# Filler transposes between the first twelve products of the experts and of the second attention, on eight cores

## The chip, the cores and the metric

The kernel runs on one Trainium2 chip, as one program on all 8 of its NeuronCores (cores 0 to 3 are one die, 4 to 7 the other). The metric is the device time in microseconds of the slowest core. A profile is one execution of the program; it gives every core's span, from its first to its last instruction, and the clock that TensorE was granted, as a share of 2.4 GHz.

## The reference

Two transformer layers with modulated normalization, on hidden states of 2 x 512 tokens x 512 columns. The first layer has an attention with two kinds of keys (grouped heads and latent heads, 32 heads of 128) and a mixture of three experts; the second has a causal attention with 32 query heads on 8 groups and a gated MLP.

```python
mod = (_silu(L0_c) @ L0_wmod).reshape(L0_c.shape[0], 6, 1, -1)
sa, ca, ga, sb, cb, gb = ...
h = _layernorm(x, axis=-1) * (1 + ca) + sa
x = x + ga * _L0_attn_ref(h, ...)          # grouped attention + latent attention
h = _layernorm(x, axis=-1) * (1 + cb) + sb
x = x + gb * _L0_ffn_ref(h, ...)           # three experts, two picked
...
h = _layernorm(x, axis=-1) * (1 + ca) + sa
x = x + ga * _L1_attn_ref(h, ...)          # causal attention, 32 heads on 8 groups
h = _layernorm(x, axis=-1) * (1 + cb) + sb
x = x + gb * _L1_ffn_ref(h, ...)           # silu(gate) * up, then down
```

The experts compute `pre = h @ w1 + b1` for three experts, a tanh, gelu or silu of it, and `act @ w2 + b2`; a softmax gate picks two experts of a batch by its first token.

## The kernel before

Four cores work on each of the two batches. Every core computes the first attention and the experts for all 512 tokens of its batch (four tiles of 128 rows), and the second attention and the MLP for its own 128 tokens. The cores don't speak to each other. The stages follow one another: the first attention (`latent_attention`), the experts (`experts`), the second attention (`own_attention`) and the MLP (`gated_mlp`).

Each matrix product is made of three matmuls (`mm3`, lines 65 to 67): both factors are split into a high and a low part, and high x low, low x high and high x high are added in one PSUM bank. In this text "a product" is one call of `mm3`. ScalarE makes the high parts, VectorE or GpSimd the low ones. Weights come by DMA from SyncE into a ring of six slots and are split on the way.

The order of the work is written out by hand, engine by engine, with semaphores between them; there is no scheduler. TensorE's own list is what the change touches:

- At the start of the experts it issues 20 filler transposes (`keep_busy`, line 121: the identity, transposed into a PSUM bank that nobody reads), and then `pre_first`: the first three of expert 0's four column tiles, chunk of 128 rows by chunk, so 4 x 3 = 12 products of the form 128x512. Each chunk waits for its weights' low part (`split_done`) and for the low part of the normalized rows (`norm.lo_done`). The gating product into `ps_gate` follows.
- At the start of the second attention it issues 20 filler transposes into `ps_acc`, and then `project_first`: the first keys, values and queries (`first_items`), four chunks of each, in an order of 12 that is written out as pairs of item and chunk. `ps_acc` is next written by `out_product`, whose first product starts the bank anew.
- The first attention begins in the same way, with 16 filler transposes and then first products that wait for their weights.

The second attention then runs over 8 groups of four heads. In each group TensorE projects queries, keys and values, transposes values (line 1873) and probabilities (line 1938), computes scores, the weighted values and the output products.

Of the kernel before, what the change touches and what calls it, by code (L numbers as in the profile page):

```python
# [61 lines left out]
def mm3(pe, out, a, b, start, stop):  # L62

    (ah, al), (bh, bl) = a, b
    pe.matmul(out, ah, bl, start=start, stop=False, skip_group_check=True)  # L65
    pe.matmul(out, al, bh, start=False, stop=False, skip_group_check=True)  # L66
    return pe.matmul(out, ah, bh, start=False, stop=stop, skip_group_check=True)  # L67
# [43 lines left out]
def wait(eng, sem, n):  # L111

    if n > 0:
        eng.wait_ge(sem, n)  # L114

def keep_busy(pe, bank, ident, times):

    for _ in range(times):  # L120
        pe.transpose(bank[:, 0:P], ident[:], ident[:])

class Norm:
# [111 lines left out]
def latent_attention(nc, outer, a, ident, modT, gates, hT, acc, x, ps_wide, ring, norm, next_norm, prefetch):  # L236
# [99 lines left out]
    with Scope(nc, "a0") as sc:  # L336
# [621 lines left out]
        def _(pe):  # L958
# [137 lines left out]
            def fill(t):  # L1096

                wait(pe, bank_free, use["wo", HEADS - 1, 0])
                keep_busy(pe, bank_of(("wo", HEADS - 1, 0)), ident, 8)
# [7 lines left out]
            norm.rows_tensor(pe)  # L1107
            pe.wait_ge(silu_done, 2)
            keep_busy(pe, ps_x[:, 0], ident, 16)
            project_first()  # L1110
            for s in range(FIRST_STEP, 0):
# [33 lines left out]
def experts(nc, outer, a, ident, modT, gates, hT, x, ps_wide, ring, raw_in, norm, next_norm, prefetch):  # L1145
# [5 lines left out]
    with Scope(nc, "moe", outer) as sc:  # L1151
# [21 lines left out]
        ps_gate = sc.ps("ps_gate", [P, 512])  # L1173
# [24 lines left out]
        FIRST = 3  # L1198

        def pre_bank(m):  # L1200

            return ps_out[:, m] if m < FIRST else ps_pre[:, m % 3]
# [7 lines left out]
        with nc.Block() as block:  # L1210

            @block.sync
            def _(sp):
                sp.dma_start(gw[:, :, 0:E], a["L0_ffn_gate_w"][0:D].rearrange("(c p) e -> p c e", p=P)).then_inc(gw_in, 16)
                small = [(vision[:], a["vision"], table_in), (ones[:], a["ones"], table_in), (first[:], a["first"], table_in),
                         (gw_ratio[:], a["L0_ffn_gate_w"][D].partition_broadcast(P), small_in),
                         (gb[:], a["L0_ffn_gate_b"].partition_broadcast(P), small_in), (b1[:], a["L0_ffn_b1"], small_in),
                         (b2[0:E], a["L0_ffn_b2"], small_in)]
                for n, (e, m, c) in enumerate(pieces):
                    if n < NC:  # L1220
                        continue
                    wait(sp, split_done, n - RAW + 1)
                    sp.dma_start(raw[:, n % RAW, :], a["L0_ffn_w2" if m else "L0_ffn_w1"][e, c * P:(c + 1) * P, :]).then_inc(
                        raw_in[n % RAW], 16)
                    if n == RAW - 1:
                        sp.wait_ge(b2_clear, 1)
                        for to, source, loaded in small:
                            sp.dma_start(to, source).then_inc(loaded, 16)
                sp.wait_ge(split_done, len(pieces))
                prefetch(sp)  # L1230
# [189 lines left out]
            @block.tensor  # L1420
            def _(pe):
                def pre(e, tiles=range(FT)):
                    for f in tiles:
                        m = e * FT + f
                        if m >= 2 * FIRST:
                            pe.wait_ge(a_lo, m - 2)
                        for c in range(NC):
                            if f == 0:
                                pe.wait_ge(split_done, piece_n[e, 0, c] + 1)
                            last = mm3(pe, pre_bank(m), w1[:, e % 2, c, f * P:(f + 1) * P], hT[:, c, :], c == 0, c == NC - 1)  # L1430
                        last.then_inc(pre_done, 1)

                def pre_first():

                    for c in range(NC):
                        pe.wait_ge(split_done, c + 1)
                        pe.wait_ge(norm.lo_done, c + 1)
                        for f in range(FIRST):
                            last = mm3(pe, pre_bank(f), w1[:, 0, c, f * P:(f + 1) * P], hT[:, c, :], c == 0, c == NC - 1)
                            if c == NC - 1:  # L1440
                                last.then_inc(pre_done, 1)

                def out(e, tiles=range(TB)):
                    pe.wait_ge(split_done, piece_n[e, 1, NC - 1] + 1)
                    pe.wait_ge(a_lo, (e + 1) * FT)
                    for t in tiles:
                        n = output_n[e, t]
                        wait(pe, added, n - 2)
                        for f in range(FT):
                            last = mm3(pe, ps_out[:, n % 3], aT[:, e, f, t * P:(t + 1) * P], w2[:, e % 2, f, :], f == 0,  # L1450
                                       f == FT - 1)
                        last.then_inc(out_done, 1)

                def biases():
                    pe.wait_ge(b2_lo, 1)
                    pe.wait_ge(wT_lo, 1)
                    for t in range(TB):
                        n = output_n["b2", t]
                        wait(pe, added, n - 2)
                        mm3(pe, ps_out[:, n % 3], wT[:, t * P:(t + 1) * P], b2_split[:, :], True, True).then_inc(out_done, 1)  # L1460

                keep_busy(pe, ps_out[:, 0], ident, 20)
                pre_first()
                pe.wait_ge(gw_lo, 1)
                for c in range(NC):
                    last = mm3(pe, ps_gate[0:4], gw_split[:, c, :], hT[:, c, :], c == 0, c == NC - 1)
                last.then_inc(rows_done, 1)
                pe.wait_ge(abs_done, NC)
                pre(0, range(FIRST, FT))
                pe.wait_ge(table_in, 16 * 3)  # L1470
                pe.wait_ge(part_done, NC)
                pe.matmul(ps_misc[:, 0:2 * NC], ones[:], abs_sums[:].rearrange("p s c -> p (s c)"), start=True,
                          stop=True).then_inc(sums_done, 1)
                pe.wait_ge(rows_copied, 1)
                for t in range(TB):
                    last = pe.transpose(gate_cols[:, t, :], logit_rows[:, t * P:(t + 1) * P], ident[0:4, 0:4])
                last.then_inc(logits_done, 1)
                pre(1, range(1))
                pe.wait_ge(exp_done, 1)

                pe.matmul(ps_misc[:, 64:64 + E], first[:], expd[:, 0], start=True, stop=True).then_inc(one_done, 1)
                pre(1, range(1, FT))
                pre(2, range(1))
                pe.wait_ge(weighed, 1 + E)
                for t in range(TB):
                    last = pe.transpose(ps_misc[0:4, t * P:(t + 1) * P], weight[:, t, :], ident[:])
                last.then_inc(turned_w, 1)
                pre(2, range(1, FT))
                biases()
                for e in range(E):  # L1490
                    out(e)
                next_norm.rows_tensor(pe)
# [29 lines left out]
def own_attention(nc, outer, a, ident, modT, gates, hT, acc, x, ps_wide, ring, raw_in, norm, next_norm, x_own, wide_weights, w_in,  # L1522
# [17 lines left out]
    with Scope(nc, "a1", outer) as sc:  # L1540
# [16 lines left out]
        ps_acc = sc.ps("ps_acc", [P, 512])  # L1557
# [9 lines left out]
        def bank_of(item):  # L1567
            return ps_x[:, (use[item] - 1) % BANKS, :]
# [29 lines left out]
        with nc.Block() as block:  # L1598
# [263 lines left out]
            def _(pe):  # L1862
# [23 lines left out]

                def project_first():

                    for n, c in ((0, 0), (1, 0), (0, 1), (1, 1), (2, 0), (0, 2), (1, 2), (2, 1), (0, 3), (1, 3), (2, 2), (2, 3)):
                        kind, g = first_items[n]  # L1890
                        pe.wait_ge(split_done, piece_n["v" if kind == "vT" else kind, 0, c if kind == "q" else 0] + 1)
                        if kind == "q":
                            pe.wait_ge(own_lo, c + 1)
                            left, right = hT_own[:, c, :], wq[:, c, :]
                        else:
                            pe.wait_ge(norm.lo_done, c + 1)
                            left, right = (wk if kind == "k" else wv)[:, 0, c, :], hT[:, c, :]
                        last = mm3(pe, bank_of(first_items[n]), left, right, c == 0, c == NC - 1)
                        if c == NC - 1:
                            last.then_inc(proj_done, 1)  # L1900
# [395 lines left out]
```

## Time and profile before

| | us |
|---|---|
| two runs of the kernel | 1085.09 and 1164.62 |
| their median | 1124.85 |
| the profiled execution, whole | 1084.32 |
| its span, slowest core (5) | 1082.4 |
| the span of its fastest core (2) | 1070.1 |
| TensorE busy on core 5 | 1045.8 |

The times of an engine's instructions come from the profiled execution, from the first instruction of the core in question. On core 5 the first attention takes about 780 us, the experts from 781 to 869, the second attention from 874 to 1045, and the MLP the rest.

### The profile page before, as it was taken

To read this page: it belongs to the slowest core of one execution; us is meant where nothing else is said; L and a number is where in the kernel's file an instruction comes from. 1 tells how busy PE (TensorE), PEld (TensorE's weight loads), DVE (VectorE), ACT (ScalarE), POOL (GpSimd) and SP (SyncE) were. 2 spreads that over 40 slices of the span, in tenths; PEclk is the share of its full clock that TensorE was granted. 3 is DMA by queue.
4 is the path that set the end of the run, shared out by engine and by line. 5 is a ranking of instruction groups with operands and counts; after the bars stand their busy time and mean duration, and the time that the engine had idled before them with its cause. 6 is when DMAs were issued, how large, how long until landed. Compare 5 with 4: busy or idle time off the path is not lost. (4 is left out here: it accounts for less than half of the span.)

```text
span 1082.4 us, 17224 instructions; the slowest of 8 cores (1070.1 to 1082.4 us)
## 1 busy us (share of the span) xinstructions
PE 1045.8 (97%) x5359; PEld 883.7 (82%) x5359; DVE 669.0 (62%) x1660; ACT 740.8 (68%) x1686; POOL 643.4 (59%) x514
## 2 busy tenths in 40 slices
PE   7989999999999999999999999999899998999987
PEld 4868888888888888888888888888677876888876
DVE  5666657767675775766677566656663245454467
ACT  5888858867776876787687688667483156656564
POOL 3677646755854774675577377546276247757543
PEclk9999999999999999999999999999987877888887
DMA  8222313313131331323222121120251235554463
GB/s 248 61 58 56 112 31 102 104 48 88 54 104 40 93 108 44 94 59 93 65 78 60 44 70 53 49 69 1 49 144 58 59 92 152 144 139 134 113 191 101
DMA packets 77921, 93.68 MB, mean 87 GB/s; under 512 B 5924, under 2 KB 42916, under 8 KB 77832
## 3 DMA queue, kind: packets, MB, share of 16 engines
q1 hardware_dynamic: 77686, 92.51, 30.6%
q8 instruction: 45, 0.74, 0.3%
q14 instruction: 44, 0.36, 0.1%
q10 hardware_dynamic: 146, 0.07, 0.0%
HBM read 92.04 MB, written 0.26 MB: 85 GB/s over the span
## 5 line engine op out<-in xcount | busy, mean ns | idle before, releaser
L556 POOL TENSOR_TENSOR a_rope<-a_rope,a_sin 128x512 f32<-128x512 f32 x70 | 90.7, 1296 | 233.9 <-ACT a_rope L614 233.9
L637 ACT ACTIVATE a_prob<-a_prob,a_neg 128x384 f32<-128x384 f32 (+3 forms) x256 | 141.1, 554 | 31.6 <-DVE a_neg L830 30.5
L830 DVE CUSTOM_DVE_ANT_0 a_prob<-wide_ps_wide,a_mask 128x384 f32<-128x384 f32 (+3 forms) x256 | 115.2, 484 | 27.7 <-PE wide_ps_wide L67 25.8
L857 DVE TENSOR_TENSOR a_pT_lo<-a_ps_t,a_pT_hi 128x384 fp32r<-128x384 f32 (+1 forms) x192 | 111.0, 592 | 18.8 <-ACT a_pT_hi L646 16.1
L65 PE MATMUL a_ps_x<-a_wo_lo,a_oT_hi 128*128 128x512 f32 (+1 forms) x260 | 107.2, 412 | 1.5 <-issue 1.0
L874 DVE SCALAR_TENSOR_TENSOR all_acc<-a_ps_x,a_inv,all_acc 128x512 f32<-128x512 f32 x116 | 86.7, 748 | 31.2 <-issue 29.1
L646 ACT ACTIVATE a_pT_hi<-a_ps_t 128x384 fp32r<-128x384 f32 (+1 forms) x192 | 92.2, 515 | 14.4 <-PE a_ps_t L1055 13.2
L67 PE MATMUL a_ps_x<-a_wo_hi,a_oT_hi 128*128 128x512 f32 (+1 forms) x260 | 101.3, 390 | 0.0
L66 PE MATMUL a_ps_x<-a_wo_hi,a_oT_lo 128*128 128x512 f32 (+1 forms) x260 | 100.7, 387 | 0.0
L544 POOL TENSOR_TENSOR a_wo_lo<-wide_ring,a_wo_hi 128x512 fp32r<-128x512 f32 x65 | 84.9, 1306 | 24.0 <-ACT a_wo_hi L603 24.0
L559 POOL TENSOR_TENSOR a_rope<-a_rope 128x512 f32<-128x512 f32 x70 | 91.8, 1312 | 10.4 <-POOL a_rope L556 0.4
L1055 PE MATMUL a_ps_t<-all_ident,a_prob 128*128 128x128 f32 x640 | 93.6, 274 | 3.2 <-DVE a_pT_lo L857 2.6
L1055 PEld LDWEIGHTS a_ps_t<-all_ident,a_prob 128*128 128x128 f32 x640 | 74.6, 140 | 18.6 <-issue 5.5
L755 DVE TENSOR_TENSOR a_rope<-a_ps_x,a_cos 128x512 f32<-128x512 f32 x69 | 47.6, 689 | 61.6 <-ACT a_rope L614 61.6
L850 DVE TENSOR_TENSOR a_oT_lo<-wide_ps_wide,a_oT_hi 128x512 fp32r<-128x512 f32 x64 | 44.1, 688 | 52.7 <-ACT a_oT_hi L655 52.7
L65 PE MATMUL wide_ps_wide<-a_keysT_lo,a_qT_hi 128*128 128x256 f32 (+2 forms) x224 | 74.8, 334 | 1.5 <-POOL a_keysT_lo L565 1.5
L67 PE MATMUL wide_ps_wide<-a_keysT_hi,a_qT_hi 128*128 128x256 f32 (+2 forms) x224 | 74.1, 331 | 0.0
L66 PE MATMUL wide_ps_wide<-a_keysT_hi,a_qT_lo 128*128 128x256 f32 (+2 forms) x224 | 74.0, 330 | 0.0
L655 ACT ACTIVATE a_oT_hi<-wide_ps_wide 128x512 fp32r<-128x512 f32 x64 | 37.8, 591 | 46.4 <-PE wide_ps_wide L67 46.0
L664 ACT ACTIVATE a_prob<-a_prob,a_ratio 128x128 f32<-128x128 f32 (+3 forms) x128 | 61.5, 556 | 5.4 <-DVE a_ratio_sum L844 5.1
L65 PEld LDWEIGHTS a_ps_x<-a_wo_lo,a_oT_hi 128*128 128x128 f32 x260 | 49.2, 189 | 13.2 <-DVE a_rope L755 3.1
L565 POOL TENSOR_TENSOR a_keysT_lo<-a_rope,a_keysT_hi 128x512 fp32r<-128x512 f32 x39 | 50.3, 1290 | 14.1 <-ACT a_keysT_hi L626 14.1
(429 smaller groups left out, 3190.8 us busy)
## 6 DMA issues: line engine op xcount, KB each, us to landing
wide_ring<-in_L_attn_w_q SPq DMA_DIRECT2D x64, 256.0 KB, 4.2
wide_ring<-in_L_attn_w_o SPq DMA_DIRECT2D x64, 256.0 KB, 2.7
all_x<-in_L_wmod SPq DMA_DIRECT2D x10, 1024.0 KB, 6.9
wide_ring<-in_L_attn_w_lv SPq DMA_DIRECT2D x32, 256.0 KB, 2.7
wide_ring<-in_L_attn_w_lo SPq DMA_DIRECT2D x32, 256.0 KB, 2.7
wide_ring<-in_L_ffn_w SPq DMA_DIRECT2D x24, 256.0 KB, 3.1
wide_ring<-in_L_attn_w_v SPq DMA_DIRECT2D x16, 256.0 KB, 3.2
wide_ring<-in_L_attn_w_k SPq DMA_DIRECT2D x16, 256.0 KB, 3.7
```

What stands on the lines that cost most here:

```text
L65: pe.matmul(out, ah, bl, start=start, stop=False, skip_group_check=True)
L66: pe.matmul(out, al, bh, start=False, stop=False, skip_group_check=True)
L67: return pe.matmul(out, ah, bh, start=False, stop=stop, skip_group_check=True)
L544: pool.tensor_tensor(lo, raw_of(piece), hi.bitcast(F32), ALU.subtract).then_inc(split_done, 1)
L556: pool.tensor_tensor(swapped[:, n % 2], swapped[:, n % 2], k["sin"][:], ALU.mult).then_inc(sin_done, 1)
L559: pool.tensor_tensor(turned[:, n % 2], turned[:, n % 2], swapped[:, n % 2], ALU.add).then_inc(rot_done, 1)
L637: act.activation(row, row, ACT.Exp, bias=neg[:, u % 2, i:i + 1], scale=-1.0, accum_out=total[:, u % 4, i:i + 1]).then_inc(exp_done, 1)
L646: act.activation(pT.hi[:, part], ps_t[:, (3 * u + pc) % 2, 0:part.stop - part.start], ACT.Copy).then_inc(pT_hi, 1)
L830: dve.tensor_tensor_reduce(prob[:, u % 2, SCORE_AT[i]:SCORE_AT[i] + (i + 1) * P], ps_s[:, bank, at:at + (i + 1) * P], k["mask"][:, S - (i ...
L857: dve.tensor_tensor(pT.lo[:, part], ps_t[:, (3 * u + pc) % 2, 0:part.stop - part.start], pT.hi[:, part].bitcast(F32), ALU.subtract).then_i ...
L874: dve.scalar_tensor_tensor(total_to[:, t, :], bank_of(item), inv[:, h % 4, t:t + 1], total_to[:, t, :], ALU.mult, ALU.add).then_inc(bank_f ...
L1055: last = pe.transpose(ps_t[:, n % 2, at:at + P], prob[:, u % 2, SCORE_AT[i] + j * P:SCORE_AT[i] + (j + 1) * P], ident[:])
```

## The change

A function `gentle(n)` gives a number of filler transposes that falls by one with every three steps: 4 - n // 3, and none below zero. In the experts each of the first twelve products is followed by that many (n from 0 to 11), written into `ps_gate`. In the second attention each of the twelve, except the first, is preceded by that many (n from 3 to 13), written into `ps_acc`. That is 4+4+4+3+3+3+2+2+2+1+1+1 = 30 and 3+3+3+2+2+2+1+1+1+0+0 = 18 transposes.

```diff
+def gentle(n):
+
+    return max(4 - n // 3, 0)
...
                             last = mm3(pe, pre_bank(f), w1[:, 0, c, f * P:(f + 1) * P], hT[:, c, :], c == 0, c == NC - 1)
                             if c == NC - 1:
                                 last.then_inc(pre_done, 1)
+                            keep_busy(pe, ps_gate, ident, gentle(FIRST * c + f))
...
-                    for n, c in ((0, 0), (1, 0), (0, 1), (1, 1), (2, 0), (0, 2), (1, 2), (2, 1), (0, 3), (1, 3), (2, 2), (2, 3)):
+                    turns = ((0, 0), (1, 0), (0, 1), (1, 1), (2, 0), (0, 2), (1, 2), (2, 1), (0, 3), (1, 3), (2, 2), (2, 3))
+                    for place, (n, c) in enumerate(turns):
                         kind, g = first_items[n]
+                        if place:
+                            keep_busy(pe, ps_acc, ident, gentle(place + 2))
                         pe.wait_ge(split_done, piece_n["v" if kind == "vT" else kind, 0, c if kind == "q" else 0] + 1)
```

TensorE at the start of the experts, as a piece of the difference (`moe_ps_out` holds the first three column tiles, `moe_ps_gate` is the bank that takes the transposes, `all_ident` the identity):

```order
 L121 MATMUL moe_ps_out<-all_ident 128x128 x20
 L65 MATMUL moe_ps_out<-wide_hT_lo,moe_w_hi 128x512
 L66 MATMUL moe_ps_out<-wide_hT_hi,moe_w_lo 128x512
 L67 MATMUL moe_ps_out<-wide_hT_hi,moe_w_hi 128x512
+L121 MATMUL moe_ps_gate<-all_ident 128x128 x4
```

Four transposes now stand behind the first product; the other eleven products are followed in the same way, by the numbers above.

TensorE at the start of the second attention, before (`a_ps_x` are the banks of the projections, `a_wk` and `a_wv` the weights of keys and values):

```order
L121 MATMUL a_ps_acc<-all_ident 128x128 x20
L65 MATMUL a_ps_x<-wide_hT_lo,a_wk_hi 128x512
L66 MATMUL a_ps_x<-wide_hT_hi,a_wk_lo 128x512
L67 MATMUL a_ps_x<-wide_hT_hi,a_wk_hi 128x512
L65 MATMUL a_ps_x<-wide_hT_lo,a_wv_hi 128x512
```

And after the change, at the same place:

```order
L121 MATMUL a_ps_acc<-all_ident 128x128 x20
L65 MATMUL a_ps_x<-wide_hT_lo,a_wk_hi 128x512
L66 MATMUL a_ps_x<-wide_hT_hi,a_wk_lo 128x512
L67 MATMUL a_ps_x<-wide_hT_hi,a_wk_hi 128x512
L121 MATMUL a_ps_acc<-all_ident 128x128 x3
L65 MATMUL a_ps_x<-wide_hT_lo,a_wv_hi 128x512
```

Three transposes now stand between the first product of the keys and the first of the values. No row of another engine moves.

## Rows read from the trace of the kernel before

**Rows 1.** Spans and mean granted clock of two of the cores.
```profile
core 3: 1072.3 us, clock 0.968
...
core 5: 1082.4 us, clock 0.946
```

**Rows 2.** Page, TensorE's granted clock in 40 slices of 27 us, core 5.
```profile
PEclk9999999999999999999999999999987877888887
```

**Rows 3.** Timeline of TensorE, core 5, experts' start: start us, us, line, operation.
```profile
781.28 2.38 PE L121 MATMUL moe_ps_out<-all_ident 128*128 128x128 f32 x20 [1.09 <-PEq L95]
783.61 0.47 PE L65 MATMUL moe_ps_out<-wide_hT_lo,moe_w_hi 128*128 128x512 f32 x1
783.91 0.40 PE L66 MATMUL moe_ps_out<-wide_hT_hi,moe_w_lo 128*128 128x512 f32 x1
...
787.79 0.41 PE L65 MATMUL moe_ps_out<-wide_hT_lo,moe_w_hi 128*128 128x512 f32 x1
...
788.28 0.43 PE L67 MATMUL moe_ps_out<-wide_hT_hi,moe_w_hi 128*128 128x512 f32 x1
...
794.85 0.43 PE L65 MATMUL moe_ps_gate<-wide_hT_lo,moe_gw_split_hi 128*4 128x512 f32 x1
```

**Rows 4.** Windows, core 5: stretch, us, busy by engine, PEclk, DMA share, GB/s.
```profile
789.00:830.00 41.00, 40.87 (x160) 31.55 (x160) 23.63 (x67) 28.62 (x49) 35.41 (x27) 0.81 0.40 116
...
830.00:834.00 4.00, 4.00 (x12) 3.19 (x11) 0.18 (x1) 0.00 (x0) 0.11 (x1) 0.56 0.00 0
834.00:868.00 34.00, 34.00 (x130) 28.30 (x130) 11.06 (x22) 5.47 (x10) 6.26 (x5) 0.81 0.19 47
...
877.00:890.00 13.00, 13.00 (x54) 10.65 (x52) 5.54 (x11) 8.54 (x19) 6.60 (x7) 0.81 0.62 148
```

**Rows 5.** Windows of single microseconds, three of core 3, then two of core 0.
```profile
788.00:789.00 1.00, 1.00 (x6) 0.83 (x5) 0.68 (x2) 1.00 (x5) 0.65 (x1) 0.87 0.27 31
951.00:952.00 1.00, 1.00 (x9) 0.96 (x9) 0.75 (x3) 0.72 (x3) 0.00 (x0) 0.90 0.01 2
952.00:953.00 1.00, 1.00 (x6) 0.84 (x5) 1.00 (x3) 1.00 (x3) 0.00 (x0) 1.00 0.00 0
...
951.00:952.00 1.00, 1.00 (x10) 1.00 (x9) 0.67 (x4) 0.71 (x3) 0.00 (x0) 0.81 0.21 80
1045.00:1046.00 1.00, 0.68 (x6) 0.61 (x6) 0.58 (x2) 0.16 (x2) 0.00 (x0) 0.88 0.00 0
```

**Rows 6.** First attention's start, core 5: timeline of TensorE, then one window.
```profile
16.17 0.50 PE L65 MATMUL a_ps_x<-wide_hT_lo,a_wo_hi 128*128 128x512 f32 x1 [0.22 <-DVE wide_hT_lo L198]
...
18.38 0.50 PE L65 MATMUL a_ps_t<-wide_hT_lo,a_wq_hi 128*128 128x512 f32 x1 [0.57 <-POOL a_wq_lo L544]
...
20.07 0.50 PE L65 MATMUL a_ps_t<-wide_hT_lo,a_wk_hi 128*128 128x512 f32 x1 [0.72 <-POOL a_wk_lo L544]
...
20.00:29.00 9.00, 8.80 (x36) 6.68 (x37) 3.99 (x9) 5.46 (x11) 3.77 (x5) 1.00 0.83 257
```

**Rows 7.** Timeline of TensorE, line 1873: two of core 5, then two of core 3.
```profile
913.26 0.72 PE L1873 MATMUL a_ps_x<-all_ident,a_misc 128*128 128x128 f32 x4
...
1029.02 0.71 PE L1873 MATMUL a_ps_x<-all_ident,a_misc 128*128 128x128 f32 x4
...
1001.86 0.62 PE L1873 MATMUL a_ps_x<-all_ident,a_misc 128*128 128x128 f32 x4
...
1018.72 0.62 PE L1873 MATMUL a_ps_x<-all_ident,a_misc 128*128 128x128 f32 x4
```

**Rows 8.** Timeline of TensorE, core 5: four transposes between two products at full clock.
```profile
30.44 0.60 PE L981 MATMUL a_ps_x<-all_ident,a_misc 128*128 128x128 f32 x4
30.80 0.49 PE L65 MATMUL wide_ps_wide<-a_wlv_lo,wide_hT_hi 128*128 128x512 f32 x1
31.12 0.39 PE L66 MATMUL wide_ps_wide<-a_wlv_hi,wide_hT_lo 128*128 128x512 f32 x1
```

**Rows 9.** Chain of waits that ended last, core 5: its longest link.
```profile
1046.72 18.84 DMA mlp_wd<-in_L_ffn_W_down
```

## The prediction

> **What bounds the kernel now.** I read the cores' spans first. The slowest core, 5, spans 1082.4 us at a mean granted clock of 0.946; core 3 of the same program ends 10.1 us sooner at 0.968 [rows 1]. So the granted clock tells the cores apart, and the next view is the page's row of TensorE's clock in 40 slices: it is full for 29 slices, to about 785 us, and 0.7 to 0.8 of full from there nearly to the end [rows 2]. TensorE is busy all of that time, so each tenth of clock is time. The timeline of core 5 shows the fall itself. Twenty filler transposes end, the first expert's products start at 783.61 with nothing between them, and for 17 matmuls from 783.91 to 787.79 one starts every 0.228 us; 25 matmuls from 788.28 to 794.85 take 0.263 us each [rows 3]. The windows give the granted clock of these stretches as 0.81 of 2.4 GHz, between the two levels of 1.2 and 2.4, with TensorE busy in nearly all of 789 to 830, all of 834 to 868 and all of 877 to 890 [rows 4].
>
> How long the clock stays down is told by two cores. Core 3 falls within 788 to 789 and is back at 1.00 by 952; core 0 is still at 0.81 then, though its TensorE does the same work, and rises only within 1045 to 1046 [rows 5]. Core 3's clock was down for about 163 us (951.5 - 788.3). If core 0's was down for as long after its last cause, that cause lies at 1045.5 - 163 = 882, an estimate: some 6 us after the second attention's first products, where a clock that is low already shows no second fall. So I read two causes, the two places that the change touches, of which core 3 was spared the second. What the engine did before each is alike: transposes and lulls, then products without a gap. Where the first attention begins, the products also come after transposes, but with idle gaps of 0.57 and 0.72 us between them in the first 4 us, and close up later; there the clock stays at 1.00 [rows 6]. After 952, core 3 does its dense products at 1.00 to the end of that attention.
>
> What comes behind cannot eat a gain: the last link of the chain is a DMA of 18.84 us, issued when the second attention has ended [rows 9]; it moves with that end.
>
> **What the change adds.** 30 transposes in the experts (4, 4, 4, 3, 3, 3, 2, 2, 2, 1, 1, 1, one lot behind each product of three matmuls) and 18 in the second attention (3, 3, 3, 2, 2, 2, 1, 1, 1 ahead of the second to the tenth product, none ahead of the last two). They add no wait, no DMA and no work on another engine; they write a bank that nothing reads before a later product overwrites it. They stand in TensorE's own queue, and behind them stand the products of the same lot, for which ScalarE and VectorE wait.
>
> Cost of one: the 20 in a row take 783.61 - 781.28 = 2.33 us, 0.117 us each [rows 3]. A lot between products: four start at 30.44 and the next product at 30.80, whose second matmul starts 0.32 later rather than 0.228, so 0.36 + 0.09 = 0.45 us, 0.113 each [rows 8]. A lot of one has the same 0.09 for a single transpose, at most 0.2 us. I take 0.117: 30 x 0.117 = 3.5 us and 18 x 0.117 = 2.1 us, 5.6 together; the six lots of one add at most 6 x 0.08 = 0.5 and a clock of 0.81 in the second place 0.3, so the upper bound is 6.4. The lower bound is not zero: TensorE has no gap in the first twelve products of either place [rows 3, 4] that could take them in, nor in the stretches behind. I take 5.6 as fully on the path.
>
> **What the change may remove.** If the clock does not fall at 788, the matmuls of 789 to 830 and 834 to 868 run at 0.228 instead of 0.263, 13.3% less: (41 + 34) x 0.133 = 10.0 us. If it is not down in the second attention either, 877 to 890 gives 13 x 0.133 = 1.7 us. The groups of heads behind it can be read off directly: on core 5 the transposes of line 1873 that stand once in each of the six groups from 913.26 to 1029.02 are 115.76 / 6 = 19.29 us apart; on core 3 at full clock they come after 1018.72 - 1001.86 = 16.86 us [rows 7]. That is 2.43 us a group and 14.6 for six. Between 890 and 912 TensorE waits on other engines and I count nothing; nor behind 1029, where core 3 needs 53.6 us to its end, and core 5 53.4. The most that can go is 10.0 + 1.7 + 14.6 = 26.3 us.
>
> Whether it goes is the open term, and the trace of before has no row with such a mixture of products and transposes at either place. Its two ends are 0 and 26.3 us. The nearest row is the start of the first attention [rows 6]: from 16.17 to 20.07 three products of some 0.7 us stand in 3.9 us, and from 20 to 29 TensorE is busy for 8.80 of 9 us, at 1.00. In the changed experts the first product with its four transposes takes 0.68 + 0.47 us, the last with one 0.68 + 0.12 to 0.2, so products fill 60% of the first steps and 80 to 85% of the last. That is about as loose at the start as the row, and it tightens more slowly. I take the end of 26.3 us, as the nearest row has it.
>
> **The sum**, for the profiled execution: 1084.3 us (1.9 us around a span of 1082.4), + 5.6 - 26.3 = 1063.6 us. The two runs shown are 1085.09 and 1164.62, with a median of 1124.85; the profiled execution agrees with the lower within 0.1%, and my number is for runs like it, a ratio of 0.981. A measurement of this kernel can tell about 2%, 22 us, from no change.
>
> **Rivals.**
> A. The clock falls all the same, only later, because the products run without gaps once the twelve are done, and both places pay for transposes that buy nothing: 1084.3 + 5.6 = 1089.9 us, slower. For it: cores 0, 3 and 5 all fall at 788 [rows 3, 5], so the experts' fall is no matter of one core's luck, and their products have no gap from there to 830 [rows 4]. Against it: the first attention closes up nearly as fully after its gaps, and stays at 1.00 [rows 6]. It decides if the granted clock of the experts' 800 to 825 is 0.81 again. By the rule alone this rival's time would hold.
>
> B. One of the places is cured and the other not. The first alone: 1084.3 + 5.6 - 10.0 = 1079.9. The second alone: the clock is then low from 788 to 952 as on core 3, and the four last groups are gained, some 4 x 2.43 = 9.7: 1080.2. The slowest core sets the time, so one pair of cores that still falls is enough. For it: core 3 escapes the second fall and not the first [rows 5], so the two places are not equally hard, and the second has the shorter ramp, 18 transposes.
>
> C. The first fall goes, but a new one comes at full clock at a step that the change leaves as it is. Between 830 and 834 the clock of core 5 is down to 0.56 on the mean, behind the bias products, where the experts' output products begin [rows 4]. Falling there, at about 838, it stays low to 838 + 163 = 1001. Of the experts 41 x 0.133 = 5.5 us are kept, of the groups one and a half, 3.6: 1084.3 + 5.6 - 9.1 = 1080.8. Against it: core 3, which took the step to 0.81, shows no second fall from there.
>
> **Chances.** The forecast, both falls gone, 0.42; A 0.25; B 0.18; C 0.15. The forecast's own range is 1063.6 with 0.5 to 0.8 us more for the lots of one, and 4 us either way for what the stretches 890 to 912 and behind 1029 do: 1059 to 1069. B and C lie at 1080 to 1081, A at 1090 to 1091. The range that leaves out under 2 in 10 is 1058 to 1091. Faster by over 2% means below 1062.6: the better part of the forecast's own range, under half of 0.42, so 0.20. Slower by over 2% means above 1106, which only costs beyond A's bound would give: 0.04. The rest, 0.76, is within 2%.
>
> **What would show it.** Right: in the changed kernel's profile the granted clock is 1.00 in the experts on every core (nines past the 29th slice), their matmuls start 0.228 us apart throughout, line 1873's transposes come every 16.9 us, and line 121 counts 48 more. In the experts the gating product, the first after the twelve, comes 3.5 us later behind the first product than before. Wrong: a granted clock of 0.81 anywhere from 790 to 1045 on the slowest core. If it is low throughout, A holds; low to 952 only, or from 882 only, B; from some 838, C. If the clock is full and the time still above 1070, the removed time was not on the path, and the step that failed is the one that counts all of TensorE's seconds as the program's.

## The result and the profile after

The changed kernel takes 1066.73 us (median of 11 runs, 1065.23 to 1081.37), the kernel before on the same chip 1085.03 (median of 10). The medians differ by 18.3 us, or 1.7%; the ratio of comparable executions is 0.9866, with a 95% interval of 0.982 to 0.9912, so a gain that is clear of the noise but less than the 2% that count as a difference here. The prediction was 1063.6, a ratio of 0.981. Executions of 1087 us and more, in most of which the cores of one die stand lower than the others, occur with most kernels here; the counts below leave them out unless they say "all".

The profiled execution of the changed kernel takes 1065.23 us. First the spans and mean granted clocks of three of its cores:

```profile
core 0: 1063.2 us, clock 0.993
...
core 5: 1062.1 us, clock 0.988
...
core 7: 1063.4 us, clock 0.990
```

Core 5 stood at 0.946 and 1082.4 before [rows 1]. The page's row of the granted clock answers to [rows 2]:

```profile
PEclk9999999999999999999999999999999999999998
```

The sevens and eights behind the 29th slice are gone. The windows of core 5 say the same of the stretches that the prediction priced (the columns of [rows 4]):

```profile
789.00:830.00 41.00, 39.86 (x183) 30.24 (x182) 25.60 (x67) 28.57 (x50) 33.71 (x26) 0.99 0.43 117
834.00:868.00 34.00, 32.05 (x145) 25.80 (x144) 13.13 (x29) 6.89 (x12) 6.30 (x5) 1.00 0.18 47
877.00:890.00 13.00, 12.91 (x65) 9.93 (x63) 6.13 (x16) 7.57 (x17) 8.04 (x7) 1.00 0.42 118
```

The reader looks at the seventh figure, the granted clock, and at the first count: 183 matmuls start in the 41 us that held 160 before, 15 of them transposes of the change. TensorE is no longer busy all the time: it is idle for 1.1 us of the first stretch and 1.95 of the second, where it was idle for 0.1 in both together before. Between the two, from 830 to 834, core 5's clock is still low for a moment (0.71 on the mean, 0.56 before). Core 5's timeline of TensorE gives the landmarks that the time can be divided at:

```profile
783.76 0.47 PE L65 MATMUL moe_ps_out<-wide_hT_lo,moe_w_hi 128*128 128x512 f32 x1
784.07 0.40 PE L66 MATMUL moe_ps_out<-wide_hT_hi,moe_w_lo 128*128 128x512 f32 x1
784.30 0.39 PE L67 MATMUL moe_ps_out<-wide_hT_hi,moe_w_hi 128*128 128x512 f32 x1
784.54 0.60 PE L121 MATMUL moe_ps_gate<-all_ident 128*128 128x128 f32 x4
...
795.40 0.47 PE L65 MATMUL moe_ps_gate<-wide_hT_lo,moe_gw_split_hi 128*4 128x512 f32 x1
...
871.12 0.47 PE L65 MATMUL a_ps_x<-wide_hT_lo,a_wk_hi 128*128 128x512 f32 x1
...
905.70 0.62 PE L1879 MATMUL a_ps_x<-all_ident,a_misc 128*128 128x128 f32 x4
...
1006.83 0.62 PE L1879 MATMUL a_ps_x<-all_ident,a_misc 128*128 128x128 f32 x4
...
1010.33 2.40 PE L1947 MATMUL wide_ps_wide<-all_ident,a_prob 128*128 128x128 f32 x10 [2.88 <-DVE a_prob L1796]
```

Line 1873 of before is now line 1879. The difference of core 5, before against after, between the same instructions:

| stretch | before | after | difference | predicted |
|---|---|---|---|---|
| experts' first product to the second attention's first | 783.61 to 876.91: 93.30 | 783.76 to 871.12: 87.36 | -5.94 | -10.0 + 3.5 = -6.5 |
| from there to the transposes of [rows 7] | to 913.26: 36.35 | to 905.70: 34.58 | -1.77 | -1.7 + 2.1 = +0.4 |
| six groups of heads | to 1029.02: 115.76 | to 1006.83: 101.13 | -14.63 | -14.6 |
| from there to the span's end | to 1082.4: 53.4 | to 1062.1: 55.3 | +1.9 | 0 |

The rows add up to -20.4 on core 5, whose experts begin 0.15 us later. The slowest core is now 7, 1.3 us behind it.

The prediction had also named the gating product, the first after the twelve, as a sign: it should come 3.5 us later behind the experts' first product. [rows 3] end with the fourth product of the gate; the first stands here:

```profile
792.49 0.43 PE L65 MATMUL moe_ps_gate<-wide_hT_lo,moe_gw_split_hi 128*4 128x512 f32 x1
```

That is 8.88 us behind the first product, and 11.64 (795.40) after the change: 2.8 us later, with a part of the way before run at 0.81. Estimated from the spacings of 0.263 and 0.228 us, that part hides 0.6 us, and 3.4 is left for the 30 transposes.

Where the last row comes from begins in the last line of the fence on core 5: TensorE waits 2.88 us for VectorE's `a_prob`, where it waited 0.24 before. VectorE is late because two pairs of its own instructions take longer. Here are these pairs and GpSimd's work beside them, before and after, on core 5:

```profile
1024.78 3.81 POOL L1622 TENSOR_TENSOR a_wo_lo<-wide_ring,a_wo_hi 128x512 fp32r<-128x512 f32 x3
1028.04 0.95 DVE L1790 TENSOR_SCALAR a_prob<-a_prob,a_inv 128x384 f32<-128x384 f32 x2
1029.16 0.75 DVE L1790 TENSOR_SCALAR a_prob<-a_prob,a_inv 128x512 f32<-128x512 f32 x2
...
1004.19 3.81 POOL L1628 TENSOR_TENSOR a_wo_lo<-wide_ring,a_wo_hi 128x512 fp32r<-128x512 f32 x3
1006.15 2.26 DVE L1796 TENSOR_SCALAR a_prob<-a_prob,a_inv 128x384 f32<-128x384 f32 x2
1008.52 1.76 DVE L1796 TENSOR_SCALAR a_prob<-a_prob,a_inv 128x512 f32<-128x512 f32 x2
1008.74 2.66 POOL L1634 TENSOR_TENSOR wide_hT_lo<-all_x,wide_hT_hi 128x512 fp32r<-128x512 f32 x2 [0.74 <-ACT wide_hT_hi L1682]
```

Before, GpSimd was done 0.55 us into the first pair, and the two pairs took 1.70 us; after, it works beside most of both, and they take 4.02. On core 7 after the change the second pair meets no work of GpSimd and takes 0.75. So TensorE, faster now, brings VectorE's pairs to a moment when GpSimd is still at its splits; that the two engines hinder each other is what these rows suggest, and no run separates it. Core 2 before the change, at full clock in this stretch, had the same wait of 2.88 us. After the pause the clock of core 5 is at 0.50 (1.2 GHz) from 1010 to 1013, and the work from there to the next transposes takes 7.16 us, where it took 6.63 at 0.81 before. So the MLP's first product comes 20.6 us after the last landmark (1027.45) instead of 17.9 (1046.94), and the MLP itself gives 0.8 of that back.

### The profile page after: what moved, and what is told of

The parts are those of the page before. It is cut to its first block and busy times, and to the rows that moved or that the text cites. A ratio compares the mean times of both kernels' runs of the same rounds, so it can differ in the third digit from the quotient of the medians.

```text
span 1063.4 us, 17320 instructions; the slowest of 8 cores (1058.4 to 1063.4 us)
## 1 busy us (share of the span) xinstructions
PE 1021.7 (96%) x5407; PEld 859.2 (81%) x5407; DVE 671.0 (63%) x1660; ACT 740.1 (70%) x1686; POOL 644.3 (61%) x514
```

## The experiments

Each of the four groups of runs was made on another chip, and the kernel before ran with it. The record has no number for the chip of the result itself, called the first here, so it may be one of the other four. The chips differ in what the kernel before does on them, so this table stands ahead of the single runs. A "fall" is a drop of the granted clock from 1.00 to 0.81, and a "ramp" is the graded lot of transposes of one place. The two cores of a pair (0 and 1, 2 and 3, 4 and 5, 6 and 7) rise and fall together; "down" counts pairs whose mean granted clock is under 0.975 in an execution, as one fall of 158 to 165 us leaves it (0.96), and "twice" those under 0.955. (On the first chip the profiled execution is counted beside the 11.)

| chip, kernel | median us, all (executions) | executions under 1087 us | pairs down | of them twice |
|---|---|---|---|---|
| first, after | 1066.73 (11) | 12 | 3 of 48 | 0 |
| second, before | 1060.62 (31) | 29 | 7 of 116 | 0 |
| third, before | 1076.39 (19) | 15 | 22 of 60 | 0 |
| third, after again | 1081.9 (10) | 10 | 12 of 40 | 0 |
| fourth, before | 1084.64 (17) | 14 | 55 of 56 | 29 |
| fourth, experts alone | 1079.09 (12) | 10 | 29 of 40 | 0 |
| fifth, before | 1084.26 (17) | 14 | 56 of 56 | 35 |
| fifth, second attention alone | 1080.89 (12) | 9 | 36 of 36 | 3 |
| fifth, after again | 1084.31 (8) | 4 | 9 of 16 | 0 |

### On the second chip: what the transposes cost where the clock stays up

Four kernels. The experts' transposes alone, and the second attention's alone (each diff against the changed kernel):

```diff
-                        if place:
-                            keep_busy(pe, ps_acc, ident, gentle(place + 2))
```

```diff
-                            keep_busy(pe, ps_gate, ident, gentle(FIRST * c + f))
```

> Only the experts keep their 30 transposes; the second attention begins as before the change. Two causes (my theory: each place has a fall of its own): the clock is 1.00 through the experts and falls some 5 us after the second attention's first product, near 878, and stays at 0.81 to its end: 1066.7 - 2.1 + 1.7 + 14.6 = about 1081 us. One cause (rival: the fall in the second attention only follows from the first, the clock being low already when its products begin): the clock stays at 1.00 there too, 1066.7 - 2.1 = about 1065 us.

> Only the second attention keeps its 18 transposes; the experts begin as before. Two causes: the clock falls at 788 as before, stays low for some 163 us to about 952 and is 1.00 from there: the experts' 10.0 us come back, 1.7 us of the first products and two of the six groups, 4.9 us, and 3.4 us of transposes go: 1066.7 + 10.0 + 1.7 + 4.9 - 3.4 = about 1080 us. If the second ramp does nothing when the clock is already low, the clock rises only near 1045: about 1090 us on at least one pair of cores.

The same 48 transposes in a block ahead of each place, so that the step to dense products stays:

```diff
-                keep_busy(pe, ps_out[:, 0], ident, 20)
+                keep_busy(pe, ps_out[:, 0], ident, 50)
...
-                keep_busy(pe, ps_acc[:], ident, 20)
+                keep_busy(pe, ps_acc[:], ident, 38)
```

with both lots between the products left out.

> The same 48 transposes, but all of them ahead: 50 instead of 20 before the experts' first product and 38 instead of 20 before the second attention's, none between the products. Theory (the products must not close up at once): both falls are back, 1085.0 + 5.6 = about 1090 us. Rival (a longer run of filler ahead is enough, the place between the products does not matter): the clock stays at 1.00, about 1067 us.

The lots reversed, few first and many last:

```diff
-                            keep_busy(pe, ps_gate, ident, gentle(FIRST * c + f))
+                            keep_busy(pe, ps_gate, ident, 1 + (FIRST * c + f) // 3)
...
-                            keep_busy(pe, ps_acc, ident, gentle(place + 2))
+                            keep_busy(pe, ps_acc, ident, place // 3)
```

> The same 48 transposes between the same twelve products in the opposite order: 1, 1, 1, 2, 2, 2, 3, 3, 3, 4, 4, 4 in the experts and 0, 0, 1, 1, 1, 2, 2, 2, 3, 3, 3 in the second attention, so that the load is highest first and grows looser, and closes up at once behind the twelfth. If the growth in steps is what counts: the falls are back, about 1090 us (1081 if only one is). If any loosening of the first 8 us does: about 1067 us.

Measured: the experts alone 1063.44 us, ratio 1.0023 (1.0012 to 1.0035); the second attention alone 1063.16, 1.0004 (0.9967 to 1.0041); the block 1064.88, 1.004 (1.0029 to 1.005); reversed 1065.98, 1.0054 (1.0043 to 1.0065). The expected falls failed to come, because the kernel before has hardly any here: 23 of its 31 executions have every core above 0.98, with a median of 1060.13. In executions with all cores above 0.98 the experts' transposes cost 2.9 us (1063.03) and the second attention's 2.4 (1062.49). This is the price without the benefit: 5.3 us for both, against the 5.6 of the prediction. The four runs decide nothing on which form holds the clock. (In the one profile of the block, at 1080.99 us, cores 0 and 1 do fall at 878, behind its second lot.) The full-clock time of the kernel before, which the prediction made 1084.3 - 26.3 = 1058.0, is 1060.1.

### On the third chip: a fall at a place that the change does not touch

The changed kernel and the first three variants once more.

> The changed kernel itself once more, beside the kernel before on one chip. Where the kernel before shows the two falls here (1085 us), the change should read about 1067 us, a ratio near 0.983. Where the kernel before keeps its clock (1060 us, as in the four runs just made), my theory that the gain is nothing but the two falls gives the bare cost of the 48 transposes: 1060.1 + 5.3 = about 1065.5 us, a ratio of 1.005. A rival that lets the ramp gain something besides (fewer waits behind the first products) would give 1060 us or less.

> Experts' ramp alone. If the kernel before falls twice on this chip: two causes give about 1081 us with the clock low from some 878 on, one cause gives 1065 us. If the kernel before keeps its clock: 1060.1 + 2.9 = 1063 us either way.

> Second attention's ramp alone. If the kernel before falls twice on this chip: low from 788 to some 952 and full behind, about 1080 us; if the second ramp is idle under a low clock, 1088 to 1090 us. If the kernel before keeps its clock: 1060.1 + 2.4 = 1062.5 us.

> All 48 transposes ahead of the first products. If the kernel before falls twice on this chip: my theory gives both falls again, about 1090 us; the rival, by which a longer run of filler is enough, 1067 us. If the kernel before keeps its clock: 1060.1 + 4.3 = 1064.4 us.

Measured: the changed kernel 1081.9 us, ratio 1.0053 (0.9875 to 1.023); the experts alone 1081.34, 1.011 (0.9827 to 1.0393); the second attention alone 1078.21, 0.9959 (0.9831 to 1.0087); the block 1082.87, 1.0144 (0.986 to 1.0428). None is told apart from the kernel before, which itself changes between 1060.5 and 1076 here, a case that none of the four expectations has. Windows of core 2 of the changed kernel show why:

```profile
60.00:70.00 10.00, 7.96 (x45) 6.67 (x46) 5.97 (x15) 7.30 (x20) 7.99 (x7) 1.00 0.24 71
75.00:230.00 155.00, 154.91 (x736) 135.17 (x735) 92.02 (x239) 108.71 (x257) 94.36 (x76) 0.81 0.26 73
787.00:788.00 1.00, 1.00 (x6) 0.75 (x6) 0.94 (x3) 0.09 (x1) 0.00 (x0) 1.00 0.00 0
788.00:789.00 1.00, 1.00 (x9) 0.76 (x7) 0.97 (x2) 0.20 (x1) 0.00 (x0) 1.00 0.00 0
```

The clock falls at 73.8, in the first attention, stays at 0.81 for 158 us, and never again. Core 2's timeline of TensorE shows what stood ahead:

```profile
66.38 0.39 PE L67 MATMUL a_ps_x<-wide_hT_hi,a_wq_hi 128*128 128x512 f32 x1
68.26 0.41 PE L65 MATMUL wide_ps_wide<-a_keysT_lo,a_qT_hi 128*128 128x384 f32 x1 [1.49 <-POOL a_keysT_lo L570]
68.51 0.34 PE L66 MATMUL wide_ps_wide<-a_keysT_hi,a_qT_lo 128*128 128x384 f32 x1
```

A pause of 1.49 us, then products without a gap, and 5.5 us later the fall: much the sequence that [rows 3] show at the experts, where core 5 falls at 788.0, 4.4 us behind the first product. All four profiles of this chip have it on one or two pairs, at 73.3 to 74.7, whatever stands at the experts and the second attention. In executions with all cores above 0.98 the changed kernel takes 1065.66 and 1066.01, the kernel before 1060.45 and 1060.56: again 5.3 us for the transposes.

### On the fourth chip: the experts alone, and a third ramp

Here the kernel before takes 1084.64 us, as on the first chip, and half of its pairs are down twice. The experts alone:

> Only the experts' 30 transposes, on another chip. Theory (each ramp keeps off the fall of its own place): where the kernel before falls at 788 and 882 on this chip (1085), the fall of the experts goes and that of the second attention stays: 1085 - 10.0 - 1.7 + 3.5, and so 1077 to 1082 as the prediction had it for one place cured. Rival (the first fall brings the second, so that curing the first is enough): 1085 - 26.3 + 3.5 = about 1063. Rival (a fall only moves to the next pause): 1085 to 1090. Where the kernel before falls at 73 to 75 us on this chip (1076), the theory expects the same falls in e1, 1076 + 3.5 = about 1080; where it keeps its clock (1060), 1063.5.

Measured 1079.09 us (12 executions), ratio 0.9965 (0.9942 to 0.9987). Windows of core 4, with the clock as seventh figure:

```profile
789.00:830.00 41.00, 39.85 (x181) 30.10 (x180) 24.92 (x65) 27.69 (x46) 34.22 (x27) 0.99 0.38 110
834.00:868.00 34.00, 31.73 (x144) 25.40 (x143) 12.72 (x28) 6.91 (x13) 6.29 (x5) 1.00 0.18 47
882.00:890.00 8.00, 7.84 (x37) 6.31 (x34) 4.93 (x16) 6.44 (x17) 5.06 (x4) 0.81 0.35 108
1000.00:1030.00 30.00, 29.76 (x149) 26.05 (x149) 16.46 (x41) 17.69 (x42) 15.10 (x12) 0.81 0.55 167
```

The experts run at full clock, and the second attention falls, here within 877 to 878, on six of the eight cores (876.4 to 877.4) and for 163 us. So the second fall exists by itself, as the prediction had inferred from the late rise of core 0 [rows 5] without being able to see it, and the first does not bring it. The rivals of one cure for both (about 1063) and of a fall that only moves (1085 to 1090) are out. No pair is down twice any more.

The third ramp, in the changed kernel, at the pause of the first attention:

```diff
+                if u == PAUSE:
+                    pe.wait_ge(o_lo, u - 2)
+                    keep_busy(pe, ps_o, ident, 14)
                 if not latent:
                     ready(("q", h, 0))
...
+                    if u == PAUSE:
+                        keep_busy(pe, ps_o, ident, gentle(3 * (place // 2)))
...
+                    if (h, t) == (0, 0):
+                        keep_busy(pe, ps_o, ident, 2)
```

> The change plus a third ramp at a place that it doesn't touch: in the first attention, before the scores of the second head, where TensorE stands idle for 1.49 us until 68.26 (core 2 of the changed kernel's second profile) and the granted clock fell from 1.00 to 0.81 at 73.8, for 158.4 us, on two of the pairs of cores. 14 transposes go into the pause, 18 between the six products behind it: 2.1 us on the path at 0.117 each, 2.1 to 2.4 with what of the 14 does not fit the pause. Theory (a fall belongs to a step in TensorE's load behind a pause, and which place falls differs between chips): where the kernel before falls at 73 to 75 us on this chip, f1 does not, so its cores stand at a mean granted clock of 0.98 or more and the time is 1066 + 2.3 = about 1068 in nearly all executions, where the changed kernel had 1082 in eight of ten. Rival (the falls of the first attention come with the load of the whole chip or its state, not with that step): the clock falls within some us of 74 on as many pairs as in the kernel before, time 1066 + 2.3 + 16 = about 1084. Where the kernel before falls at 788 and 882 on this chip (1085), both theories expect 1068 to 1070 of f1; where it keeps its clock (1060), 1068.

Measured 1102.11 us, median of 7: 1080.47, 1084.3 and five above 1088, so neither 1068 nor 1070. Two things went otherwise than written. Neither profile of this chip has a fall at 73, that of the experts alone included, so the question of the first attention was not put. And the 14 transposes did not fill the pause: their own wait, for `o_lo`, came late (core 1's timeline of TensorE),

```profile
67.12 0.39 PE L67 MATMUL a_ps_x<-wide_hT_hi,a_wq_hi 128*128 128x512 f32 x1
68.70 1.75 PE L121 MATMUL wide_ps_wide<-all_ident 128*128 128x128 f32 x14 [1.18 <-DVE a_oT_lo L856]
70.20 0.42 PE L65 MATMUL wide_ps_wide<-a_keysT_lo,a_qT_hi 128*128 128x384 f32 x1
```

so a pause of 1.18 us stays and the transposes stand behind it, on the path. What the run did show it was not made for: inside the second attention's ramp, which it shares with the changed kernel, cores 0, 1, 6 and 7 fell at 879.7 to 880.2; on core 0 this is the seventh of the twelve products.

### On the fifth chip: the second attention alone, and the change once more

> Only the second attention's 18 transposes, on another chip. On the chip of the run before this one the kernel before had 1084.6, and the experts' 30 transposes alone took away the fall at 788 on all eight cores and left that of the second attention on six (876 to 878). Theory (each ramp keeps off the fall of its own place): where the kernel before falls at 788 and again in the second attention on this chip (1083 to 1086), all or nearly all cores fall at 788 for 158 to 164 us and none falls a second time: 1085 - 14.6 + 2.4 to 1085 - 9 + 2.4, so 1073 to 1079. Rival (the second attention's ramp is inside the first fall and does nothing to the second): 1085 + 2.4 = about 1087. Rival (a fall only moves on): 1085 to 1090. Where the kernel before falls at 73 to 75 us on this chip (1076), the theory expects the same falls, 1076 + 2.4 = about 1078; where it keeps its clock (1060), 1062.5.

Measured 1080.89 us (all 12; the nine under 1087 have a median of 1077.84), ratio 0.996 (0.9935 to 0.9984). Windows of core 4:

```profile
787.00:788.00 1.00, 1.00 (x6) 0.83 (x5) 0.35 (x3) 1.00 (x5) 0.23 (x1) 0.86 0.47 54
788.00:789.00 1.00, 1.00 (x6) 0.82 (x5) 0.85 (x3) 1.00 (x5) 0.00 (x0) 0.81 0.85 239
...
950.00:951.00 1.00, 1.00 (x6) 0.86 (x5) 0.99 (x5) 1.00 (x5) 0.00 (x0) 0.81 0.77 234
951.00:952.00 1.00, 1.00 (x10) 1.00 (x9) 0.68 (x3) 0.91 (x4) 0.00 (x0) 0.88 0.20 68
952.00:953.00 1.00, 1.00 (x8) 0.92 (x8) 0.96 (x4) 0.85 (x2) 0.00 (x0) 1.00 0.00 0
```

Without the experts' ramp all eight cores fall at 787 to 788 and all rise at 951 to 952, as core 3 did before [rows 5]. Pairs that are down twice go from 35 of 56 to 3 of 36: the second ramp keeps off the second fall while the clock is low from the first. (All eight fall once more: cores 4 and 5 at 1029, in the last products of the second attention, the others at 1046 to 1047, in the MLP.)

> The changed kernel once more, on another chip; the third ramp (f1) on the chip before left two of four pairs with a fall at 880, behind the second attention's ramp that the change makes, and its median was 1102. Theory (the change keeps off both falls wherever the kernel before has them at 788 and in the second attention): 1065 to 1068 in most executions, no more than three in ten with a pair at a mean granted clock of 0.96 (1080 to 1082). Rival (the ramp of the second attention holds on some chips alone, and f1's falls at 880 are the change's own): a pair or more falls near 878 in half or more of the executions, median 1080 to 1084. Where the kernel before falls at 73 to 75 us on this chip (1076), both expect those falls and 1082, as in the changed kernel's second run; where it keeps its clock (1060), 1066.

Measured 1084.31 us as the median of all eight, against 1084.26 of the kernel before; the four under 1087 are at 1079.94 to 1080.88, with 9 of 16 pairs down; of all eight executions it is 22 of 32. Spans and clocks of four cores of the profiled one (1080.88):

```profile
core 0: 1062.3 us, clock 0.988
core 1: 1061.1 us, clock 0.991
...
core 4: 1079.0 us, clock 0.960
core 5: 1078.6 us, clock 0.961
```

and windows of its core 4:

```profile
788.00:789.00 1.00, 1.00 (x8) 0.82 (x7) 0.85 (x3) 1.00 (x4) 0.23 (x1) 1.00 0.76 169
...
877.00:878.00 1.00, 1.00 (x7) 0.78 (x6) 0.00 (x0) 0.98 (x2) 1.00 (x2) 1.00 0.49 84
878.00:879.00 1.00, 1.00 (x7) 0.75 (x6) 0.00 (x0) 0.96 (x2) 1.00 (x1) 0.95 0.60 211
879.00:880.00 1.00, 1.00 (x7) 0.80 (x5) 0.00 (x0) 0.00 (x0) 1.00 (x2) 0.81 0.54 195
```

No core falls at 788, and cores 4 to 7 fall at 878 to 879, inside the ramp: on core 4 at the seventh of its twelve products. The rival expected this, not the theory. At full clock the second ramp does not keep off the fall on half of the pairs of this chip, and one pair is enough to set the time.

## Why the prediction came out, and which of its steps did not

**The two falls are two causes, and the experts' is cured.** Shown, for the lot of 30 as it stands: the four profiles with the experts' 30 transposes on the first, the fourth (two) and the fifth chip have no core of 32 down at 788; the two without them, on the first and the fifth, have 16 of 16. (On the fourth, no profile is without them; there the pairs down twice, 29 of 56 before and none of 40 with them alone, tell the same.) The gain of that place, 10.0 - 3.5 = 6.5 us predicted, is 5.94 in the table of landmarks. What it is in these transposes that helps, their place between the products and their falling number or only that there are more of them, is argued and not shown: the block and the reversed order never ran where the kernel before falls in the experts.

**The second attention's fall is cured.** This step of the prediction holds on the first chip and failed as a general statement. There 3 of 48 pairs were down; on the fifth 9 of 16. The prediction had taken both cures from its nearest row, the start of the first attention, and gave them 0.42; that the result was measured where the second ramp mostly holds was luck, for on the fifth chip the same forecast would have been 17 us too low. The prediction's rival B, one place cured and the other not, gave 1079.9 us for the first place alone: that is what the change does on the fifth chip, 1080 to 1081, and what the experts' ramp alone does on the fourth, 1079.09. The prediction's own argument for it, a shorter ramp of 18 that starts at three, fits; that a ramp of 30 would hold there was not tried.

**The sizes.** The 14.6 us of the groups measured 14.63. The transposes cost 5.3 where 5.6 stood. Two terms set at nothing were not. The stretch of 890 to 912, together with the one before it, gave 2.2 us more than counted: TensorE is busy there for 17.3 of 22 us, not only waiting, and its mean granted clock went from 0.73 to 0.92. The end lost 1.9 us, because VectorE became late and the clock fell to 0.50 behind the pause; the prediction had priced it by core 3. They cancel, so the sum was better than its terms.

**Rival A and the rule behind it.** A, the clock falls all the same in the experts and stays down, is ruled out for them: on core 5 dense products ran at 0.99 to 1.00 from 789 to 830 and from 834 to 868, and no core's record in that profile has 0.81 before 1033. The Trainium skill's rule (TensorE: Matmul & The Clock Gate, "Seeing it yourself") has a whole die taken to 13/16 and held there while the load lasts. The share agrees with every fall here (0.81). The rest disagrees: in the changed kernel on the fourth chip with a third ramp one pair of each die fell and the other did not, and falls ended after 158 to 165 us amid dense products like those that they began in.

**Rival C,** a new fall at 838, appeared in no profile.

**What stays open.** Which property of the ramp keeps off the experts' fall, as said above. Why one chip falls in the first attention, another in the experts and a third hardly at all. Whether the change makes executions of 1087 us and more commoner: four of eight on the fifth chip and five of seven with the third ramp, against three of 17 of the kernel before on each of the two chips, and none of 12 on the first. Whether a graded start in the first attention would help on the third chip.

## What to carry to other kernels

A granted clock that drops shortly after products close up behind a pause (4.4 to 6.9 us behind the first product here) is a cost of that place, and filler between the first dozen products removed it in the experts; its price, 5.3 us for 48 transposes or 0.11 each, was paid on the chips that kept their clock as well, its gain came only where the clock falls there. So time such a change on several chips, test each place by itself, and count the pairs of cores that are down beside comparing medians. When the clock comes back, look at once at the waits behind it: TensorE then meets the other engines at other moments of their work.

## What the runs showed of the hardware that was not expected

- The same program falls at different places on different chips: in the experts and the second attention on the first and the fifth, and by its pairs that are down twice on the fourth, at 73 to 75 in the first attention on the third, mostly nowhere on the second, though in one profile there (the block ahead) cores 0 and 1 fell at 878 and cores 6 and 7 at 73.5 to 73.7.
- The unit of a fall is a pair of cores: the two of a pair fell and rose within 0.5 us of each other in the profiles, two pairs of one die need not do the same.
- A fall lasts 158 to 165 us whatever runs meanwhile; one in the MLP ends with the MLP's products: cores 4 and 5 had one at 1054 before, and after the change cores 4 to 7 fall at 1033.7 to 1035.0 and stay at 0.81 to 1060 or later, the MLP's end. Core 0 without that fall ends at 1063.2 and core 7 with it at 1063.4, so it costs nothing that shows.
- Two pairs of VectorE's instructions (128x384 and 128x512, f32) take 0.62 and 0.75 us where GpSimd is idle (core 2 before, at 999.9 and 1001.1) and up to 2.26 and 1.76 us beside GpSimd's splits (core 5 after).
